# Last dense term and a third layer moved into the last gram, and unused matmuls in two gaps of TensorE

## The edit

The third layer of tile 2 and the dense term of the last tile's first layer move from ahead of the last two groups of transposes to the middle of the last gram. VectorE's copy of tile 2's result goes behind its copy of the gathered groups. Six matmuls of the identity with itself, whose result nobody reads, follow the gram, and two more follow the transposes of its pairs. They are float32, 128x128 by 128x128.

```diff
+KEEP = 6
+KEEP_MORE = 2
...
+            def keep_warm(count):
+
+                for _ in range(count):
+                    pe.matmul(turned[:, 1, 0, :], identity[:], identity[:], start=True, stop=True)
...
-            for _ in range(WARM):
-                pe.matmul(turned[:, 1, 0, :], identity[:], identity[:], start=True, stop=True)
+            keep_warm(WARM)
...
             layer2(2, range(C1))
-            layer3(2)
-            layer1_dense(3)
             transposes(3, 3)
             transposes(3, 4)
-            gram_part(LAST, range(Q))
+            gram_part(LAST, range(0, Q // 2))
+            layer3(2)
+            layer1_dense(LAST)
+            gram_part(LAST, range(Q // 2, Q))
+            keep_warm(KEEP)
             turn_pairs(LAST)
+            keep_warm(KEEP_MORE)
             layer1_pairs(LAST, range(C1))
...
             relu_h2(2)
+            copy_groups([(3, 3), (3, 4)])
             copy_y(2)
-            copy_groups([(3, 3), (3, 4)])
             turn_gram(LAST)
```

## The program it belongs to

```python
combined = jnp.concatenate([dense_features[:, None, :], sparse_features], axis=1)
interactions = jnp.einsum('bfd,bgd->bfg', combined, combined)
iu, ju = jnp.triu_indices(F, k=1)
interactions_flat = interactions[:, iu, ju]
z = jnp.concatenate([dense_features, interactions_flat], axis=1)
...
h = jnp.concatenate([z, r_dense_features], axis=1)
h = jnp.maximum(h @ W_top1 + b_top1, 0.0)
h = jnp.maximum(h @ W_top2 + b_top2, 0.0)
y = h @ W_top3
```

## The kernel as it stood

| | |
|---|---|
| time, median of 3 runs | 122.34 us (121.66 to 122.47) |
| profiled execution | 121.84 us, span 120.0 us |
| TensorE matmuls busy | 104.5 us (87%) |
| VectorE busy | 66.8 us (56%) |
| ScalarE busy | 34.4 us (29%) |
| share of TensorE in the chain that ended last | 75% |
| mean granted clock of TensorE | 0.972 of full speed |

### Profiler output for the unedited kernel

One profiled execution on the slowest core, in us unless ns is written; L12 is line 12 of the kernel. 1 busy time (PEld: TensorE's weight loads), 2 busy tenths in 40 slices (PEclk: granted clock), 3 DMA queues, 4 the chain that ended last, 5 costly groups with the idle time before them and its releaser, 6 DMA issues.

```text
span 120.0 us, 3513 instructions
## 1 busy us (share of the span) xinstructions
PE 104.5 (87%) x1558; PEld 72.2 (60%) x1558; DVE 66.8 (56%) x126; ACT 34.4 (29%) x51; POOL 66.0 (55%) x75
## 2 busy tenths in 40 slices
PE   4968999999999999999698759999999996416993
PEld 4933545454545545454287649988987975415990
DVE  4089999999999999950034604911354223070022
ACT  4111566270707172433310312401241241001200
POOL 2777776777767777677777677776740000000000
PEclk9999999999999999999999999999999999995589
DMA  1799999999797999212122222221220000000000
GB/s 53 244 260 297 260 260 261 257 261 230 193 238 199 274 250 252 75 44 59 51 49 71 49 57 57 49 66 49 62 53 0 5 0 0 5 0 5 3 0 1
DMA packets 5736, 13.80 MB, mean 115 GB/s; under 512 B 1845, under 2 KB 1845, under 8 KB 5721
## 3 DMA queue, kind: packets, MB, share of 16 engines
q1 hardware_dynamic: 3544, 9.11, 28.8%
q0 software_dynamic: 2176, 4.46, 15.1%
HBM read 13.57 MB, written 0.00 MB: 113 GB/s over the span
## 4 chain that ended last, share of the span: by engine, by line
PE 75%; DVE 12%; issue 6%; DMA 4%; ACT 1%; SPq 0%; DVEq 0%
PE gram L253 13%; PE gram L257 13%; PE layer_ps L287 12%; PE gram L249 12%; PE gram L271 11%; PE layer_ps L318 6%; PE turned L238 5%; DVE grams L500 5%; DMA ids_wide<-small_ids 4%; DVE onehot L515 2%; PE layer_ps L281 2%; PE layer_ps L327 2%; DVE cols L402 2%; DVE rest L525 1%; DVE h L486 1%
## 5 line engine op out<-in xcount | busy, mean ns | idle before, releaser
L219 POOL DMA_INDIRECT rows<-table,ids_sb x68 | 65.2, 959 | 21.8 <-issue 20.4
L515 DVE TENSOR_SCALAR onehot<-ids,row_number 125x512 bf16<-125x512 f16 x72 | 23.3, 392 | 4.1 <-ACT ids L438 4.1
L271 PE MATMUL gram<-cols 128*32 128x28 f32 x1024 | 13.4, 196 | 6.8 <-issue 4.8
L249 PE MATMUL gram<-onehot,table 125*128 125x512 bf16 x72 | 17.0, 379 | 1.0 <-DMA table<-table 1.0
L402 ACT COPY cols<-turned 128x512 f32<-128x512 f32 (+1 forms) x14 | 13.1, 950 | 15.0 <-PE turned L238 15.0
L253 PE MATMUL gram<-onehot,rest 125*128 125x512 bf16 x72 | 17.0, 379 | 0.3 <-DVE rest L525 0.3
L257 PE MATMUL gram<-onehot,low 125*128 125x512 bf16 x72 | 17.0, 379 | 0.0
L271 PEld LDWEIGHTS gram<-cols 128*32 128x32 f32 x1024 | 11.2, 109 | 9.7 <-issue 7.9
L443 ACT COPY cols<-gram 128x512 f32<-128x512 f32 x9 | 9.6, 1064 | 24.2 <-PE gram L257 24.2
L287 PE MATMUL layer_ps<-pairs,w1p 126*128 126x128 f32 x96 | 14.6, 316 | 0.9 <-ACT pairs L432 0.9
L402 DVE COPY cols<-turned 128x512 f32<-128x512 f32 (+1 forms) x6 | 5.6, 939 | 16.9 <-PE turned L238 16.9
(11 more groups left out here) (33 smaller groups left out, 55.2 us busy)
## 6 DMA issues: line engine op xcount, KB each, us to landing
table<-table SPq DMA_DIRECT2D x9, 448.0 KB
ids_wide<-small_ids SPq DMA_DIRECT2D x9, 256.0 KB, 7.0
rows<-table,ids_sb POOLq DMA_INDIRECT x68, 6.1
w1p<-w_pairs SPq DMA_DIRECT2D x1, 756.0 KB
w1d<-w_dense SPq DMA_DIRECT2D x1, 512.0 KB, 7.1
w2s<-w SPq DMA_DIRECT2D x1, 512.0 KB, 11.5
table<-table SPq DMA_DIRECT2D x9, 52.0 KB
dense_sb<-dense SPq DMA_DIRECT2D x1, 256.0 KB, 7.7
```

What stands on the lines that cost most here:

```text
L219: pool.indirect_dma_start(rows[:, t, n, :], None, tables[n], bass.IndirectOffsetOnAxis(ap=ids_sb[:, t, f - 1:f].bitcast(U32), axis=0)).the ...
L249: pe.matmul(found_ps[j % 2], table_halves[:, j % TABLES, 2 * c * D + 1:2 * (c + 1) * D:2], onehot[:, j % HOTS, c, :], start=(c == 0), stop ...
L271: last = pe.matmul(gram_rows[Q * k:Q * (k + 1), q, 0:G], one, one[:, 0:G], start=True, stop=True)
L515: dve.tensor_scalar(onehot[:, j % HOTS, c, :], ids16[0:VP, j % 2, :], row_number[:, c:c + 1], None, ALU.is_equal).then_inc(onehot_ready, 1)
```

## Forecast, written ahead of the run

From the last transposes on, a single chain with nothing beside it was taken to set the time. 122.3 us less 1.4 for the move and 2.7 for the clock gave 118.2 us, 8 times in 10 between 116.9 and 119.9.

## On the chip

Run time went down by 3.6%.

The kernel with the change takes 117.70 us (median of four executions, 117.39 to 119.61), before it 122.32 us; the ratio is 0.964, with a 95% interval of 0.960 to 0.969. It is faster. The 119.61 us come from one execution with a mean granted clock of 0.985 in place of 1.00, and the ratio leaves it out. The profiled execution took 117.45 us, with a span of 115.6 us in place of 120.0.

A forecast was written before the change was run, and what follows sets the result against it.

The forecast's parts named there:

- the move: Last transposes and last gram: they start some 1.8 us earlier, 1.47 us comes back inside the gram; estimated gain 1.4 us.
- The clock's gain: Last tile's tail at full clock: first layer 2.4 us shorter, pair transposes 0.4 us; estimate 2.7 us.
- The reason given for it: Behind the gram and pair transposes: six and two unused matmuls should hold the clock and delay next to nothing.
- the order: Ahead of and inside the last gram: 0.4 us gained by order alone, the moved pieces taking 1.47 us there.
- its filling: Hole of 1.93 us in the last gram: slow matmuls give the fetch time; about 1 us expected to be filled.
- a wait for instructions: Last gram: TensorE's hole of 1.93 us is most likely a wait for its own instructions.
- The way to a slower kernel: Gram and tail: clock falls, unused matmuls cost 0.6 us, hole stays, second opens (1.9 us): 124.4 us; over 1% slower 0.02.

## Afterwards

### Why the prediction was right, and where a step of it was not

The forecast was 118.2 us, the kernel takes 117.7 us in place of 122.3. Two things changed: the third layer of tile 2 and the dense term of the last tile moved into the middle of the last gram (the move), and eight unused matmuls, six behind that gram and two behind the pair transposes. The main cause of the gain is TensorE's clock in the last tile's tail. Before, the granted clock went from 1.00 to 0.50 of full speed (2.4 to 1.2 GHz) at 108 us, after TensorE had been idle for 1.93 us inside the last gram and for 2.5 us behind it. From the end of that gram to the last result's copy the kernel then took 12.23 us; with the change, at full clock throughout, it takes 9.47 us. That is 2.76 us of the 4.34 that the two profiled executions differ by in this last part. The other 1.58 us came with the move, up to the end of the gram.

- **The clock's gain was forecast at 2.7 us; it measured 2.76.** The first layer of the last tile went from 5.36 to 2.92 us, the duration of the same layer in tile 2, and the pair transposes from 0.92 to 0.56. The unused matmuls took 1.6 us behind the gram and 0.6 behind the transposes, both inside waits for VectorE and ScalarE, and delayed nothing.
- **The reason given for it was only half right.** I had the eight unused matmuls hold the clock and added the move's gain to theirs as if the two were separate. Put into the old order alone, the eight gave 121.58 us; the mean clock was 1.00 in one execution of four, which took 119.23 us, and in the profiled one, at 121.51 us, the clock fell at 107 us, in the middle of them, behind a hole of 2.36 us. The move alone, without the eight, gave 120.66 us beside 122.52: the gram ended 1.44 us earlier than before (1.55 with the whole change), but the first layer took 5.46 us. With the old order kept, the eight in place and six more unused matmuls in the middle of the gram, the clock held in all four executions and the kernel took 119.62 us. So, on four executions of each kernel, it is TensorE's work inside the gram together with that behind it that keeps the clock. The forecast came out near because the change brings both at once.
- **The move was forecast at 1.4 us; it measured 1.58, by two misses that partly cancel.** The gram starts 1.88 us earlier, since the last transposes no longer wait behind the third layer, the dense term and VectorE's relu; 1.57 us come back as those two run inside the gram, and the gram's own pieces take 0.15 us longer. That leaves 0.16 us for the order, where I had 0.4. The rest is the hole in the gram, 1.93 us before and 0.55 after. I had put 1 us on its filling; it was 1.38.
- **That the hole is a wait for instructions was called most likely, and the runs bear it out.** With the moved work at instruction 240 of the gram in place of 128, the hole was 2.25 us long and stood behind 237 gram instructions in place of 224, and the kernel took 119.41 us, 1.7 more than the changed one. With twelve unused instructions in the gram's middle and the twelve useful ones ahead of the gram, it stood behind 212 and was 0.31 us. In all eight traces a 16 KB packet of the instruction queue moves 2.3 to 2.7 us before TensorE goes on, whether 0.27 or 2.36 us of that time are idle. The Trainium skill, "Runtime: NRT & Kernel Launch", section "Instruction fetch mechanics", says that an engine's instructions come in blocks of 16 KiB, fetched while the current ones run. The trace agrees with the size: 12 packets carry 0.20 MB. The section also calls the cost of a block boundary "mostly hidden"; here up to 2.36 us of one were not, and the measurement decides.
- **The way to a slower kernel did not come about.** It needed the clock to fall all the same, the old hole to stay and a second one to open in the tail. In the chain of the changed kernel no wait for issue behind the gram is longer than 0.14 us.

What stays open is what exactly makes the clock fall. With the two matmuls behind the transposes but not the six, one profiled execution idled for 2.51 us behind the gram and its clock stayed up there, but it had fallen from 72.4 to 75.8 us, behind a hole of 1.12 us in an earlier gram. With the moved work late in the gram, the clock stood at 1.00 in the profiled execution in spite of a hole of 2.25 us, and two of the other three had a mean clock of 0.985. The changed kernel itself had one execution of four with a mean clock of 0.985. The changed kernel makes the fall rarer (three of four at 1.00, while none of 21 executions of the kernel before had more than 0.972); that it excludes it is not shown, and where the clock fell in executions without a profile is not known. The six are worth having: without the six and the two, none of ten executions had a mean clock above 0.986, and with the six but without the two all four were at 1.00. With the six in place the two show no effect behind the gram: that stretch lasts 9.47 us with and without them.

### What to carry to other kernels

In a run of very short matmuls (here 224 in 2.08 us) TensorE can outrun its own instruction supply. A wait for "issue" that keeps its place in the instruction stream is the sign. Longer work that has to be done anyway, put ahead of that place and inside the run, hides most of it (0.55 us left of 1.93). Before filling idle time with unused matmuls to save the clock, look at the whole stretch, holes inside the last busy piece included: with the eight in the old order the mean clock stayed at 0.97 in three executions of four, and in the profiled one, behind a hole of 2.36 us, the fillers ran at half clock and held up the next layer by 0.2 us. A piece of work that is taken out of the path and put back inside another piece counts on both sides (1.88 us won and 1.57 lost here); what is left is mainly the hole that it covers.

### What the runs showed that I had not expected

- The delay from an instruction packet to TensorE's next instruction hardly varies (2.3 to 2.7 us in the eight traces), so the hole is this delay less the work that TensorE still has in hand: 2.38 - 0.45 = 1.93 us before, 2.57 - 2.03 = 0.54 with the change.
- The clock can fall while TensorE is busy: in the old order with the eight, TensorE was busy throughout the window from 106 to 107 us and from 107 to 108 us, and the granted clock was 1.00 in the first and 0.53 in the second. The Trainium skill, "TensorE: Matmul & The Clock Gate", section "What's actually happening", has the clock follow how busy the engine has been recently; a fall that comes in the middle of work, behind a hole of 2.36 us, agrees with that.
- The same idle stretch of 2.5 us behind the gram went with a fall at 107.2 us in one profiled kernel (the move alone) and with none there in another (the two matmuls behind the transposes added). The fall came while the transposes ran, where the first of the two would only start, so the two hardly explain the difference.
- A fall in the middle of the kernel costs time too: from 72.4 to 75.8 us, in the kernel with the two but not the six, twelve instructions of a first layer took 2.77 us in place of 1.50. Two executions of the kernel with the moved work late in the gram, at a mean clock of 0.985, were no slower than those at 1.00.
